# Splitting the weights on ScalarE and VectorE, loading the next x alone, and data laid out by partition

### What does this kernel compute?

```python
def _hla_forward(x, Wq, Wk, Wv, Wo):          # 16 heads of 32, GAMMA = 0.99
    ...
    def step(carry, qkv):
        S_K, C_QV, G = carry
        q_t, k_t, v_t = qkv
        C_prev = GAMMA * C_QV
        k_C = jnp.einsum('bhk,bhkv->bhv', k_t, C_prev)
        G = GAMMA * G + k_t[..., :, None] * k_C[..., None, :]
        S_K = GAMMA * S_K + k_t[..., :, None] * k_t[..., None, :]
        C_QV = C_prev + q_t[..., :, None] * v_t[..., None, :]
        S_C = jnp.einsum('bhij,bhjv->bhiv', S_K, C_QV)
        o_t = jnp.einsum('bhk,bhkv->bhv', q_t, S_C - G)
        return ((S_K, C_QV, G), o_t)
    ...
def _L0_ffn_ref(x, ...):                      # w1, w2: 128 -> 512; h1, h2: 512 -> 512; w3: 512 -> 128; ternary, scaled
    h = jax.nn.silu(_tlin(x, w1_w, w1_s)) * _tlin(x, w2_w, w2_s)
    h = jax.nn.gelu(_tlin(h, h1_w, h1_s), approximate=False)
    h = jax.nn.gelu(_tlin(h, h2_w, h2_s), approximate=False)
    return _tlin(h, w3_w, w3_s)
x = x + _layernorm(_L0_attn_ref(_layernorm(x), ...))
x = x + _layernorm(_L0_ffn_ref(_layernorm(x), ...))
```

### Which lines change?

- The tables are reordered so that those that are needed first are together, and loaded in two parts; x of unit 1 is loaded by itself ahead of weight pieces 2 and 3, x of units 2 and 3 after all the weight pieces.
- x and the result lie in memory by partition: `(P, U, NCU, D)` for each core, so that a row of one unit in one partition is 1,024 contiguous bytes and not two of 512; the host arranges them.
- GpSimd splits nothing. ScalarE makes all high halves, VectorE all low halves. The magnitude of the low halves of pieces 4 to 13 is taken by ScalarE (Abs with a sum) in place of VectorE's reduce, and piece 4's split moves from slot 1 to slot 2.
- In the first slots the low half of piece 0 comes after the norm of unit 0, and the first part of the norm of unit 1 after the first qs.
- TensorE has 13 warm-up matmuls in place of 11, and 4 after the first transposes.

```diff
-WARM_START, WARM_NORM = 11, 7
+WARM_START, WARM_XT, WARM_NORM = 13, 4, 7
...
-TABLES = [("ident", P), ("tri", P), ("gain", T), ("kappa_row", T), ("kappa", NC), ("eps_t", NC)]
+TABLES = [("ident", P), ("kappa", NC), ("eps_t", NC), ("tri", P), ("kappa_row", T), ("gain", T)]
+FIRST_TABLES = P + 2 * NC + P + TU
...
+        OE_STAGED, X2_STAGED = NPROJ + 6, NPROJ + 8
...
-        def piece_of_slot(slot):
-
-            n = NPROJ + slot - 1
-            return n if NPROJ <= n < NRAW else None
+        def pieces_of_slot(slot):
+
+            return [n for n in range(NPROJ, NRAW) if min(n - NPROJ + 2, 10) == slot]
...
-            sp.dma_start(table[:, P:], tables[:, P:]).then_inc(s_table, 16)
+            sp.dma_start(table[:, P:FIRST_TABLES], tables[:, P:FIRST_TABLES]).then_inc(s_table, 16)
+            sp.dma_start(x_all[:, 1], x[:, 1]).then_inc(s_x1, 16)
             for n in (2, 3):
                 sp.dma_start(raw[n][1], raw[n][0]).then_inc(s_raw[n], 16)
-            sp.dma_start(x_all[:, 1:], xs[:, 1:]).then_inc(s_xs, 16)
-            sp.dma_start(scale[:], scales.rearrange("p (k m) -> p k m", k=4)).then_inc(s_scale, 16)
+            sp.dma_start(table[:, FIRST_TABLES:], tables[:, FIRST_TABLES:]).then_inc(s_table2, 16)
             for n in range(NPROJ, NRAW):
                 sp.dma_start(raw[n][1], raw[n][0]).then_inc(s_raw[n], 16)
+            sp.dma_start(x_all[:, 2:], x[:, 2:]).then_inc(s_xs, 16)
+            sp.dma_start(scale[:], scales.rearrange("p (k m) -> p k m", k=4)).then_inc(s_scale, 16)
...
-                sp.dma_start(outs[u], outt[:, u % 2]).then_inc(s_out[u % 2], 16)
+                sp.dma_start(out[:, u], outt[:, u % 2]).then_inc(s_out[u % 2], 16)
...
+                    if kind == "xt" and u == 0:
+                        keep_warm(WARM_XT)
...
+            def low_magnitude(n):
+                act.wait_ge(s_split, n + 1)
+                if n > NPROJ:
+                    act.wait_ge(s_low, n - NPROJ)
+                fn(magnitude[:], raw[n][2][1].bitcast(F32), ACT.Abs, accum_out=low_top[:, n - NPROJ:n - NPROJ + 1]).then_inc(s_low, 1)
+
-            for n in range(NPROJ // 2):
-                high_half(n)
+            high_half(0)
...
                 for f in fills(slot):
                     fill(*f)
+                    if f == (0, "xt", 0):
+                        high_half(1)
+                    if f in ((0, "kv", 0), (0, "kv", 1)):
+                        high_half(2 + f[2])
+                for n in pieces_of_slot(slot):
+                    high_half(n)
+                for n in pieces_of_slot(slot - 2):
+                    low_magnitude(n)
...
                 for norm in norms(slot):
-                    moments(*norm)
+                    if slot != 0:
+                        moments(*norm)
+                if slot == 1:
+                    dve.wait_ge(s_table2, 16)
...
+                if slot == 0:
+                    low_half(3)
+                for norm in norms(slot):
+                    normalise(*norm)
                 if slot == FIRST_SLOT:
                     low_half(0)
-                for norm in norms(slot):
-                    normalise(*norm)
                 for f in fills(slot):
                     fill(*f)
-                if slot == FIRST_SLOT:
-                    for n in range(1, NPROJ // 2):
-                        low_half(n)
-                if piece_of_slot(slot - 1) is not None:
-                    n = piece_of_slot(slot - 1)
-                    dve.wait_ge(s_split, n + 1)
-                    m = nc.vector.tensor_reduce(low_top[:, n - NPROJ:n - NPROJ + 1], raw[n][2][1].bitcast(F32),
-                                                mybir.AxisListType.X, ALU.max, apply_absolute_value=True)
-                    if n == NRAW - 1:
-                        m.then_inc(s_low, 1)
+                    if f == (0, "xt", 0):
+                        low_half(1)
+                    if f == (0, "qk", 0):
+                        moments(*norms(0)[0])
+                        low_half(2)
+                for n in pieces_of_slot(slot - 1):
+                    low_half(n)
...
-                if slot == NRAW - NPROJ + 1:
-                    pool.wait_ge(s_low, 1)
+                if slot == NRAW - NPROJ + 3:
+                    pool.wait_ge(s_low, NRAW - NPROJ)
                     nc.gpsimd.tensor_reduce(flag[:], low_top[:], mybir.AxisListType.XYZWC, ALU.max).then_inc(s_flag, 1)
```

More of the change, by code:

```diff
@@ L152, in build @@
             at += width
-        ident, tri, gain, kappa_row, kappa, eps_t = (view[n] for n, _ in TABLES)
+        ident, kappa, eps_t, tri, kappa_row, gain = (view[n] for n, _ in TABLES)
         low_top, flag, held = sb("low_top", [P, 2 + 2 * NM]), sb("flag", [1, 1]), sb("held", [P, 1])
+        magnitude = sb("magnitude", [P, 512])
         warm = sb("warm", [P, 512], BF16)
@@ L187, in build @@
         s_ident, s_table, s_scale, s_last = sem("ident_loaded"), sem("tables_loaded"), sem("scales_loaded"), sem("output_weights_loaded")
+        s_table2 = sem("late_tables_loaded")
         s_hi, s_split = sem("weights_hi"), sem("weights_split")
-        s_x0, s_xs = sem("first_x_loaded"), sem("x_loaded")
+        s_x0, s_x1, s_xs = sem("x_of_unit0_loaded"), sem("x_of_unit1_loaded"), sem("x_loaded")
         s_out = [sem(f"out_stored{i}") for i in range(2)]
@@ L242, in build @@
         NRAW, NPROJ = len(raw), 4
+        OE_STAGED, X2_STAGED = NPROJ + 6, NPROJ + 8
         s_raw = [sem(f"raw_weights{n}_loaded") for n in range(NRAW)]
-        def piece_of_slot(slot):
-            n = NPROJ + slot - 1
-            return n if NPROJ <= n < NRAW else None
+        def pieces_of_slot(slot):
+            return [n for n in range(NPROJ, NRAW) if min(n - NPROJ + 2, 10) == slot]
         @block.sync
         def _(sp):
-            xs = x.rearrange("b (h c p) d -> p (b h) c d", h=HALVES, p=P)
-            outs = out.rearrange("b (h c p) d -> (b h) p c d", h=HALVES, p=P)
-            sp.dma_start(x_all[:, 0], xs[:, 0]).then_inc(s_x0, 16)
+            sp.dma_start(x_all[:, 0], x[:, 0]).then_inc(s_x0, 16)
             sp.dma_start(raw[0][1], raw[0][0]).then_inc(s_raw[0], 16)
@@ L536, in fill @@
                     if u == 0:
-                        act.wait_ge(s_split, NRAW)
+                        act.wait_ge(s_split, X2_STAGED)
                     fn(x2[:, u], f_v[f], ACT.Copy).then_inc(s_yc, 1)
@@ L603, in _ @@
                     if u == 1 and j == 0:
-                        act.wait_ge(s_split, NRAW)
+                        act.wait_ge(s_split, OE_STAGED)
                     w = P + 2 * DK * (c < NC - 1)
@@ L628, in moments @@
                 if name == "ln1":
-                    dve.wait_ge(*((s_x0, 16) if u == 0 else (s_xs, 16)))
+                    dve.wait_ge((s_x0, s_x1, s_xs, s_xs)[u], 16)
                 elif name == "ln2a":
@@ L775, in _ @@
             tt = nc.gpsimd.tensor_tensor
[L777 to L782, removed]
             pool.wait_ge(s_set, 1)
@@ L835 @@
     arrays = {
-        "x": a["attn_x"],
+        "x": a["attn_x"].reshape(NCORES, U, NCU, P, D).transpose(0, 3, 1, 2, 4),
         "w_qk": np.stack([wq, wk], 2).reshape(D, 8 * P),
@@ L850 @@
     nc = bacc.Bacc("TRN2", target_bir_lowering=False, num_devices=NCORES)
-    shapes = {n: v.shape for n, v in arrays.items()} | {"x": (BATCHES, T, D)}
+    shapes = {n: v.shape for n, v in arrays.items()} | {"x": (P, U, NCU, D)}
     aps = {n: nc.dram_tensor(n, s, F32, kind="ExternalInput").ap() for n, s in shapes.items()}
-    out = nc.dram_tensor("out", (BATCHES, T, D), F32, kind="ExternalOutput").ap()
+    out = nc.dram_tensor("out", (P, U, NCU, D), F32, kind="ExternalOutput").ap()
     build(nc, *aps.values(), out)
-    in_maps = [arrays | {"x": np.ascontiguousarray(arrays["x"][i * BATCHES:(i + 1) * BATCHES])} for i in range(NCORES)]
+    in_maps = [arrays | {"x": arrays["x"][i]} for i in range(NCORES)]
     r = run_bass_kernel_spmd(nc, in_maps, core_ids=list(range(NCORES)))
-    return np.concatenate([r.results[i]["out"] for i in range(NCORES)])
+    stored = np.stack([r.results[i]["out"].reshape(P, U, NCU, D) for i in range(NCORES)])
+    return np.ascontiguousarray(stored.transpose(0, 2, 3, 1, 4)).reshape(B_ALL, T, D)
```

### Where does the old version spend its time?

One profiled execution on the slowest core, in us unless ns is written; L12 is line 12 of the kernel. 1 busy time (PEld: TensorE's weight loads), 2 busy tenths in 40 slices (PEclk: granted clock), 3 DMA queues, 4 the chain that ended last, 5 costly groups with the idle time before them and its releaser, 6 DMA issues.

```text
span 211.5 us, 8385 instructions; the slowest of 8 cores (208.6 to 211.5 us)
## 1 busy us (share of the span) xinstructions
PE 188.5 (89%) x3609; PEld 162.0 (77%) x3609; DVE 140.6 (66%) x407; ACT 90.3 (43%) x218; POOL 60.1 (28%) x93
## 2 busy tenths in 40 slices
PE   7395989999999997999999987999999997989960
PEld 2194878887889885788999876889899876778950
DVE  2517497999867997764596475754586794646752
ACT  2232343333343336565544335674233454459420
POOL 1066475878864221101021121211320100200011
PEclk9999699999999999999999999999999999999997
DMA  5999600000000000000000000000000000000001
GB/s 115 190 304 243 182 5 3 3 3 3 5 5 3 3 6 0 5 3 0 3 3 3 3 2 28 3 3 5 3 3 3 3 28 0 3 2 0 5 27 29
DMA packets 5831, 6.55 MB, mean 31 GB/s; under 512 B 544, under 2 KB 3872, under 8 KB 5792
## 3 DMA queue, kind: packets, MB, share of 16 engines
q1 hardware_dynamic: 5792, 5.98, 10.7%
HBM read 5.45 MB, written 0.52 MB: 28 GB/s over the span
## 4 chain that ended last, share of the span: by engine, by line
PE 59%; DVE 18%; issue 8%; DMA 4%; POOL 4%; ACT 4%; SPq 1%; POOLq 0%; DVEq 0%; ACTq 0%
PE ps L325 8%; PE ps L283 7%; PE ps L284 7%; PE ps L312 5%; PE ps L384 5%; PE ps L372 5%; DMA kkv<-w_qk 4%; PE ps L343 4%; PE ps L282 4%; PE ps L430 4%; PE ps L352 3%; DVE pm L748 3%; DVE wt L755 2%; PE ps L463 2%; DVE pds L738 2%
## 5 line engine op out<-in xcount | busy, mean ns | idle before, releaser
L793 POOL TENSOR_TENSOR root<-ve,minus_half 128x2 f32<-128x2 f32 x16 | 11.2, 702 | 67.6 <-DVE ve L649 44.2
L589 ACT ACTIVATE pds<-ps 128x320 f32<-128x320 f32 (+1 forms) x32 | 13.6, 424 | 34.4 <-PE ps L329 25.1
L748 DVE TENSOR_TENSOR pm<-ps,table 128x512 f32<-128x512 f32 x32 | 22.0, 687 | 3.4 <-PE ps L384 2.8
L738 DVE TENSOR_TENSOR pds<-pds,table 128x128 f32<-128x128 f32 x32 | 12.6, 395 | 15.1 <-ACT pds L589 14.9
L325 PE MATMUL ps<-pm,kkv 128*32 128x128 f32 x512 | 20.7, 279 | 2.2 <-DVE pm L748 2.2
L755 DVE TENSOR_TENSOR wt<-ps,table 128x512 f32<-128x512 f32 x32 | 21.7, 679 | 0.0
L814 POOL TENSOR_TENSOR kkv<-kkv,table 128x256 f32<-128x256 f32 x16 | 9.9, 623 | 37.6 <-ACT kkv L533 36.1
L325 PEld LDWEIGHTS ps<-pm,kkv 128*32 128x32 f32 x512 | 12.2, 109 | 8.8 <-issue 7.6
L533 ACT ACTIVATE kkv<-ps 128x512 f32<-128x512 f32 x16 | 9.6, 598 | 16.2 <-PE ps L284 16.2
L283 PE MATMUL ps<-hid_lo,wh_hi 128*128 128x256 f32 x64 | 16.1, 290 | 0.4 <-DVE hid_lo L717 0.4
L372 PE MATMUL ps<-qs,kt 32*128 32x128 f32 x256 | 16.1, 321 | 0.0
(11 more groups left out here) (122 smaller groups left out, 518.9 us busy)
## 6 DMA issues: line engine op xcount, KB each, us to landing
table<-tables SPq DMA_DIRECT2D x1, 580.0 KB, 8.3
kkv<-w_qk SPq DMA_DIRECT2D x2, 256.0 KB, 6.4
kkv<-w_kv SPq DMA_DIRECT2D x2, 256.0 KB, 7.6
gel<-w SPq DMA_DIRECT2D x2, 256.0 KB, 11.1
pre<-h SPq DMA_DIRECT2D x2, 256.0 KB, 10.9
oe<-h SPq DMA_DIRECT2D x2, 256.0 KB, 9.1
x<-h SPq DMA_DIRECT2D x2, 256.0 KB, 7.8
out<-outt SPq DMA_DIRECT2D x4, 128.0 KB, 2.1
```

The costliest lines, as they stand in the source:

```text
L589: fn(pds[:, n % 8, 0:w], x_v[:, 0:w], ACT.Copy).then_inc(s_pdc, 1)
L738: tt(p_part, p_part, gain[:, c * P:(c + 1) * P], ALU.mult).then_inc(s_pg, 1)
L748: tt(pm[:, n % 2], a_v, lower, ALU.mult).then_inc(s_m, 1)
```

### What were the times without the change?

| | before |
|---|---|
| median of 3 runs | 213.61 us (213.27 to 215.46) |
| the profiled execution's own time | 213.31 us |
| its span in the trace, slowest core | 211.5 us |
| TensorE busy | 188.5 us (89%) |
| VectorE busy | 140.6 us (66%) |
| ScalarE busy | 90.3 us (43%) |
| GpSimd busy | 60.1 us (28%) |
| chain that ended last | PE 59%, DVE 18%, issue 8%, DMA 4%, POOL 4%, ACT 4% |

### Did it help?

The edit saved 1.6% of the run time.

The changed kernel took 210.51 us (median of 4 runs, 209.09 to 211.49) against 213.68 us before. The ratio is 0.984, 95% interval 0.981 to 0.987: 1.6% faster, 3.2 us between the medians, under half of the 7.1 us forecast. The profiled execution took 210.08 us, its slowest core 208.3 us; over the eight cores the mean span fell from 210.1 to 206.7 us. A span, from the first to the last instruction of a core, is about 2 us shorter than the time.

A forecast was written before the change was run, and what follows sets the result against it. TensorE was taken as busy nearly all the time late, so gains lie in the first 60 us, where it waits. Terms 4.8 + 1.2 + 1.7 - 0.7 + 0.1 = 7.1 us gave 206.5 us, range 203.8 to 210.5.

The forecast's parts named there:

- an earlier start: First slots: last projection piece ready at 13.9 us, the projection that started at 20.65 us at about 15.8; 4.8 us gained.
- the clock: Behind the start's wait: some 13 matmuls at 0.12 us instead of 0.21, if the clock holds; 1.2 us gained.
- VectorE and GpSimd no longer in each other's way: 25 to 60 us: VectorE's subtraction takes 0.29 us, not 1.33 beside GpSimd's splits, and TensorE idles less; 1.7 us gained.
- the last store: End of the kernel: larger packets of the last store; 0.1 us gained.
- a fuller ScalarE: ScalarE gets two more instructions of about 0.6 us a slot, which can hold back the pds copy; 0.7 us lost.
- the flag comes late before the branch: Counter-case: ScalarE's added instructions delay pds copies and the flag; 10 us lost against 7 gained, 217 us; chance of slower 0.03.

### Why was the forecast half right?

The forecast was 206.5 us: 4.8 us from an earlier start, 1.2 from the clock, 1.7 from VectorE and GpSimd no longer in each other's way, 0.1 from the last store, less 0.7 for a fuller ScalarE. The measured time is 210.51, at the very edge of the range of 203.8 to 210.5 and just outside it, and the gain is 3.2 us where 7.1 were forecast. The step that failed is the sum itself: it took everything won in the first 60 us to the end, and had no term for two waits that lay on the way, 2.0 us at the branch and 1.1 us in slot 3. Beside that the terms of the start were too large (4.3 us measured by the third item for the 6.0 of start and clock), and the term for VectorE and GpSimd too small (about 2.5 for 1.7 less 0.7). These two errors nearly cancel, and that is luck. The 0.1 us of the last store can't be told from the noise.

**The main cause of what was measured.** The changed kernel gains 5.6 us by the thirteenth item of 32 (69.69 us before, 64.05 after, mean of the cores), in large part from splitting the weights on ScalarE and VectorE: with pieces 2 and 3 given back to GpSimd the thirteenth item comes 1.7 us later, with pieces 4 to 13 given back 1.3. What the loads, the order of the norms and the warm-up add to it wasn't taken apart. It then gives back 2.0 us in one slot, at the branch, where TensorE waits 1.78 us for a flag that GpSimd makes too late. With nothing but the flag moved ahead of the root, that wait went on all eight cores, and the mean span of the cores over all executions fell from 207.0 to 205.4 us; with nothing but the flag made late, the kernel before got the same 1.78 us and took 216.5 us in place of 213.4.

**The start (4.8 us).** The forecast had the last projection piece split at 13.9 us and the projection behind it at 15.8. Measured: VectorE's low half of that piece ended at 14.35 and the projection began at 16.5 (before: 20.65). That is 4.1 us for the two cores compared. The mechanism holds: with pieces 2 and 3 given back to GpSimd, all else as changed, the time was 212.7 us, 2.2 more, and the second item came 2.5 us later. What the load of x of unit 1 alone, the earlier norm, the warm-up and the clock bring together is then what is left there: 22.8 to 21.5 us at the second item. Which of these brings it wasn't tried.

**The clock (1.2 us).** Before, each of the eight cores had a stretch at the lower clock in its first 25 us (five at 8 to 16 us, two at 20 to 25, one at both); after, none had in the profiled execution, though with the flag moved, or pieces 4 to 13 given back, one core of eight had such a stretch from 15 to 18 us. The term is of the right kind, but it can't be told from the start in the lead of 3.8 us at the second item and 4.3 at the third, and together the two brought less than the 6.0 forecast.

**VectorE beside GpSimd (1.7 us), and ScalarE (minus 0.7).** The first was too small and the second was nothing that could be seen. From the fourth to the thirteenth item the changed kernel is 1.4 us quicker, and another 1.1 are due from the third to the fourth (4.1 us apart before, 3.0 on the core of the changed kernel that doesn't stop). TensorE was busy for 10.00 of 10 us in each of the windows 35 to 45, 45 to 55 and 55 to 65 us, with ScalarE at 6.7, 6.7 and 5.6 us; before, TensorE had 9.8, 9.3 and 10.0, with ScalarE at 4.0, 4.0 and 3.5. So the fuller ScalarE held nothing back. With pieces 4 to 13 given back to GpSimd VectorE's subtraction took 1.32 us again and the time was 212.7 us, 2.2 above the changed kernel. The Trainium skill, SBUF — State Buffer, section "Who interferes with whom", says that a VectorE instruction with two inputs in SBUF contends with a GpSimd instruction that reads SBUF. The trace agrees: 0.29 us became 1.3, and the instruction ended together with GpSimd's, while the masking, which has an input in PSUM, stayed at 0.68 to 0.69.

**The stop in slot 3 (no term; 1.1 us).** Being earlier, TensorE came to one fixed instruction of slot 3 at about 23 us, while the loads still ran, and stopped there for 0.3 to 1.7 us on seven of eight cores, in the middle of a group and with no semaphore to wait for. With the last 0.86 MB of loads held back to about 21 us the stop was gone on seven cores, 0.2 us long on the eighth, and the time was 209.2 us. Before, TensorE reached the place at 26.6 to 28.9 us and had no stop. The Trainium skill, Runtime: NRT & Kernel Launch, section "Instruction fetch mechanics", says that each engine streams its program in blocks of 16 KiB through a DMA queue of its own. The profile has such a queue (q8, "instruction": 31 packets, 0.51 MB, so 16 KiB each), and the packets' times in the traces show what TensorE waited for. In the changed kernel the first of them after the start landed at 22.3 to 23.9 us on the seven cores that stopped, and TensorE went on 1.36 to 1.50 us after it; on core 1 it landed at 21.3, 1.85 us before TensorE came to the place. Over all kernels here, the 26 cores that stood there for 0.2 us or more went on 1.26 to 1.59 us after that packet. With the last loads held back it landed 1.4 us earlier in the mean (21.4 us against 22.8). In the kernel before it landed at 24.7 in the mean, 2.0 to 3.8 us ahead of TensorE. So the stop is a wait for a block of TensorE's own program, which comes later when more loads are under way. Why 1.3 to 1.6 us pass between the landing and the next matmul, and how the loads hold the packet up, stays open. The low use of the DMA engines is no sign against it: with the flag moved alone, core 4 stood still from 22.6 to 25.4 us with its DMA engines 4% busy, and in its finer windows the last packet to begin, after 22.9 us, is this block (it lasts from 23.00 to 23.93; the last two numbers of a line are the share of the DMA engines and GB/s, which count a packet where it begins):

```profile
22.90:23.10 0.20, 0.00 (x0) 0.00 (x0) 0.15 (x1) 0.02 (x1) 0.00 (x0) 1.00 0.32 90
23.10:25.00 1.90, 0.00 (x0) 0.00 (x0) 0.43 (x2) 0.00 (x0) 0.00 (x0) 1.00 0.00 0
```

**The branch (no term; 2.0 us).** The forecast named "the flag comes late before the branch" only among the ways to a slower kernel, tied to a slow ScalarE, and gave it no number in the sum. ScalarE was in time, with the last magnitude at 65.8 us. The diff moves the flag from slot 11 to slot 13, and a look at what stands in front of it in GpSimd's slot 13 would have shown the root of that slot's norm, waiting for VectorE. Even the trace of the kernel before had the order: GpSimd's root of slot 13 began at 73.47 us and ended at 74.17, while TensorE was through the branch at 73.73. Of the wait, the last 0.85 us lie between the end of the flag (68.57) and TensorE's first matmul (69.42): TensorE's sequencer takes 0.49 us to read the value and 0.09 for the branch.

**With both mended**, the flag made ahead of the root and the last loads held back, the kernel took 207.8 us, within the range, and the mean span over all executions was 204.1 us against 207.0. Of the 5.7 us between its median and that of the kernel before, the changed kernel had 3.2.

### What carries over to other kernels?

When work moves from one engine to another, follow what it produced to its reader: a small value that crosses engines (a flag, a maximum) belongs at the first place of the in-order program where its inputs are ready, and not behind an instruction that waits for something else. A gain at the start is kept only as far as the next point that is fixed to something else than the chain, here a flag made late in a slot and loads that run to 25 us; list those points before adding a gain to the sum. Compare leads at the same event on all cores, item by item: a lead that falls at one step names the place.

### What was not expected of the hardware?

- TensorE stopped in mid-group without a semaphore for up to 2.8 us while, or just after, about 6 MB of loads ran, and hardly did when 0.86 MB of them came later. It went on 1.3 to 1.6 us after a 16 KiB packet of the instruction queue had landed. Holding loads back can move such a stop: two cores then stood 0.35 us at 29 us, and went on 1.45 us after the next block had landed.
- A wait of 1.8 us cost 1.8 us on six cores and 3.3 us on two, where the granted clock fell to 0.50 for 3.4 us behind it. The time of the kernel is that of its slowest core, so it pays the larger price. Which core dips is not the same from one execution to the next: with the flag moved alone, three cores dipped behind the stop in slot 3 and five between 120 and 130 us.
